# Key blocks built by ScalarE, the third norm written straight into the routed rows, and another order of one iteration of a decoder block

## The edit

- ScalarE builds `kblk` itself, by four copies out of PSUM, each scaled by a column of the head mask, where GpSimd made it with one multiply from a copy `kT`. The four copies stand behind the exponentials of the first attention, between the loading of the silu table and the silu.
- The third norm writes into the routed row (`xrow`, now three buffers), and PE turns it from there; the tile `xn3` and GpSimd's copy of it are gone. ScalarE, not VectorE, copies the turned third norm out of PSUM, ahead of the exponentials of the scores.
- GpSimd does the scatter of tile n-4 first, then `xbo` and `xbout` (two buffers), the copy that keeps the third norm, and last the sum of the rotated keys.
- VectorE mixes the rotation of the queries, the routing of tile d and the weighted sum in `best_and_rotated`. TensorE does the second half of the weighted sum and the queries ahead of the shared gate, and the turning of `p1` ahead of the shared lift.
- In the beginning, TensorE waits for fewer loads, the sine tables come behind the first norm, the sum of Wo is made by VectorE alone, half by half as they land, and the loads of the rest of x and of the cross attention's weights are issued after Wo has landed.

Its core (semaphore lists, the split of `rope` and of `best_groups` into parts, and the drain behind the loop are left out):

```diff
-            sp.dma_start(bo_s[:], bo.partition_broadcast(P)).then_inc(S["w1_in"], 16)
-            sp.dma_start(hmask[:], head_mask).then_inc(S["w1_in"], 16)
-            sp.dma_start(xwk_s[:], xwk[0, :, :]).then_inc(S["w1_in"], 16)
+            sp.dma_start(bo_s[:], bo.partition_broadcast(P)).then_inc(S["w2_in"], 16)
+            sp.dma_start(hmask[:], head_mask).then_inc(S["w2_in"], 16)
+            sp.dma_start(xwk_s[:], xwk[0, :, :]).then_inc(S["w2_in"], 16)
             sp.dma_start(ctxK[:], ctxT[:, 0:P]).then_inc(S["ctxK_in"], 16)
+            sp.wait_ge(S["wo0_in"], 16)
+            sp.wait_ge(S["wo1_in"], 16)
+            sp.dma_start(xwq_s[:], xwq[:, :, 0, :]).then_inc(S["xw_in"], 16)
+            sp.dma_start(xres[:, 2:T, :], x[2 * P:TOK, :].rearrange("(t p) d -> p t d", p=P)).then_inc(S["c1_in"], 16)
+            sp.dma_start(xwv_s[:], xwv).then_inc(S["xw_in"], 16)
+            sp.dma_start(xbout_s[:], xbout.partition_broadcast(P)).then_inc(S["xw_in"], 16)
...
-            wosum_part(pool, "wosumP_step", (WOP, 512, 1, WOP), (WOP, D, 0, WOP + D))
-            pool.wait_ge(S["w1_in"], 112)
-            pool.tensor_tensor(hmask4[:], hmask[:, 0:4], hmask[:, 4:8], op=ALU.add).then_inc(S["hmask4_done"], 1)
-            pool.wait_ge(S["hmask4_done"], 1)
+            pool.wait_ge(S["w2_in"], 48)
+            pool.tensor_tensor(hmask4[:], hmask[:, 0:4], hmask[:, 4:8], op=ALU.add).then_inc(S["vblk_set"], 1)
+            pool.wait_ge(S["vblk_set"], 4)
...
-            def row(t):
+            def token(t):
+
+                if t >= 3:
+                    pool.wait_ge(S[f"scattered{t % 3}"], t // 3 * 16 * TOPK)
+                pool.tensor_copy(xrow[t % 3][:, D:D + 1].bitcast(I32), tokid[:, t:t + 1]).then_inc(S["tok_done"], 1)
+
+            def scatter(t):
 
                 pool.wait_ge(S["xn3_done"], t + 1)
-                if t >= 2:
-                    pool.wait_ge(S[f"scattered{t % 2}"], t // 2 * 16 * TOPK)
-                pool.tensor_copy(xrow[t % 2][:, 0:D], xn3[:]).then_inc(S["row_done"], 1)
-                pool.tensor_copy(xrow[t % 2][:, D:D + 1].bitcast(I32), tokid[:, t:t + 1]).then_inc(S["tok_done"], 1)
-
-            def scatter(t):
-
-                pool.wait_ge(S["row_done"], t + 1)
                 pool.wait_ge(S["tok_done"], t + 1)
                 pool.wait_ge(S["cw_done"], t + 1)
                 pool.wait_ge(S["slots_done"], t + 1)
                 for k in range(TOPK):
-                    pool.indirect_dma_start(routed, bass.IndirectOffsetOnAxis(ap=sloti[t % 2][:, k:k + 1], axis=0),
-                                            xrow[t % 2], None).then_inc(S[f"scattered{t % 2}"], 16)
+                    pool.indirect_dma_start(routed, bass.IndirectOffsetOnAxis(ap=sloti[t % 3][:, k:k + 1], axis=0),
+                                            xrow[t % 3], None).then_inc(S[f"scattered{t % 3}"], 16)
 
             pool.wait_ge(S["bo2_done"], 1)
             next_xbo(0)
 
             def step(n, live):
-                a, b, c, d = n, n - 1, n - 2, n - 3
-                if live(3):
-                    keep(d)
-                    row(d)
-                if live(0):
-                    pool.wait_ge(S["ks_done"], n + 1)
-                    pool.tensor_tensor(kr[:], kr[:], ks[:], op=ALU.add).then_inc(S["ksum_done"], 1)
+                b, d = n - 1, n - 3
+                if live(4):
+                    scatter(n - 4)
                 if more(n):
                     if first(n - 1):
                         pool.wait_ge(S["c1_in"], 176)
                     next_xbo(n + 1)
                 if live(1):
                     next_xbout(b)
-                if live(0):
-                    pool.wait_ge(S["kT_ev"], n + 1)
-                    if not first(n):
-                        pool.wait_ge(S["turned_done"], n)
-                    pool.tensor_tensor(kblk[:].rearrange("p f b h k -> p (f b) h k"),
-                                       kT[:].rearrange("p f (b k) -> p (f b) k", k=SEQ)[:, :, None, :].to_broadcast([P, 4, 4, SEQ]),
-                                       hmask4[:, None, :, None].to_broadcast([P, 4, 4, SEQ]), op=ALU.mult).then_inc(S["kblk_done"], 1)
                 if live(3):
-                    scatter(d)
+                    keep(d)
+                    token(d)
+                pool.wait_ge(S["ks_done"], n + 1)
+                pool.tensor_tensor(kr[:], kr[:], ks[:], op=ALU.add).then_inc(S["ksum_done"], 1)
...
             rsqrt(0, 0)
+            act.preload_act_table_set("silu_and_others")
             next_xn1T(0)
-            act.wait_ge(S["w1_in"], 112)
+            act.wait_ge(S["angle_step"], 7)
+            act.activation(rest, angle, ACT.Abs).then_inc(S["table_step"], 1)
+            act.activation(sinq[:], angle, ACT.Sin).then_inc(S["table_step"], 1)
+            act.activation(nsin[:], angle, ACT.Sin, scale=-1.0).then_inc(S["table_step"], 1)
+            act.wait_ge(S["table_step"], 1)
+            act.activation(cosq[:], rest, ACT.Sin, scale=-1.0, bias=1.5707963267948966).then_inc(S["table_step"], 1)
+            act.preload_act_table_set("natural_log_exp_and_others")
+            act.wait_ge(S["w1_in"], 64)
             next_qkv(0)
...
             def rotated_keys(t):
 
                 act.wait_ge(S["kTp_done"], t + 1)
-                if not first(t):
-                    act.wait_ge(S["kblk_done"], t)
-                act.activation(kT[:].rearrange("p f q -> p (f q)"), B7[:, D:2 * D], ACT.Copy).then_inc(S["kT_ev"], 1)
+                if first(t):
+                    act.wait_ge(S["vblk_set"], 4)
+                else:
+                    act.wait_ge(S["turned_done"], t)
+                for h in range(4):
+                    act.activation(kblk[:].rearrange("p f b h k -> p (f b) h k")[:, :, h, :],
+                                   B7[:, D:2 * D].rearrange("p (f k) -> p f k", k=SEQ), ACT.Copy,
+                                   scale=hmask4[:, h:h + 1]).then_inc(S["kblk_done"], 1)
...
+            def normalised_in(t):
+
+                act.wait_ge(S["xn3Tp_done"], t + 1)
+                if not first(t):
+                    act.wait_ge(S["xn3T_kept"], t)
+                act.activation(xn3T[:], B6[:, 0:D], ACT.Copy).then_inc(S["xn3T_ev"], 1)
...
                 if live(2):
                     probabilities(c, 1)
+                if live(3):
+                    exp_gate(d)
                 if live(1):
                     queries_in(b)
-                    rotated_keys(b)
                 if live(0):
                     for h in range(2):
                         r = slice(SEQ * h, SEQ * h + SEQ)
@@ -674,14 +667,15 @@
                                 act.wait_ge(S["p1Tp_done"], a)
                         act.activation(p1[r, r], B5[r, r], ACT.Exp, bias=nmx1[r, :], scale=ASCALE,
                                        accum_out=sum1[r, :]).then_inc(S["p1_done"], 1)
-                if live(3):
-                    exp_gate(d)
                 if n < 3:
                     rsqrt(0, n + 1)
-                if n == 2:
+                if n == 3:
                     rsqrt_rest()
                 if early(n) is not None:
                     act.preload_act_table_set("silu_and_others")
+                if live(1):
+                    rotated_keys(b)
+                if early(n) is not None:
                     shared_silu(early(n))
                 if first(a):
                     act.wait_ge(S["fold_step"], 3)
@@ -707,6 +701,8 @@
                     less(b)
                 if more(n):
                     next_qkv(n + 1)
+                if live(2):
+                    normalised_in(c)
...
-            wosum_part(dve, "wosumD_step", (0, WOP, 1, 0), (0, WOP // 2, 0, WOP // 2), (0, D, 0, D), (0, D, 0, 2 * D))
-            dve.wait_ge(S["wosumD_step"], 4)
-            dve.wait_ge(S["wosumP_step"], 2)
-            dve.tensor_tensor(wosum[:], prob[:, 0:D], prob[:, WOP:WOP + D], op=ALU.add).then_inc(S["wosum_done"], 1)
-
+            def half_sum(h, buf):
+
+                dve.wait_ge(S[f"wo{h}_in"], 16)
+                for k, w in enumerate((1024, 512, D)):
+                    if k:
+                        dve.wait_ge(S["wosum_step"], 3 * h + k)
+                    dve.tensor_tensor(buf[:, 0:w], buf[:, 0:w], buf[:, w:2 * w], op=ALU.add).then_inc(S["wosum_step"], 1)
+
+            half_sum(0, prob[:])
...
+            def best_and_rotated(n, a, b, c, d):
+
+                cosine, odd, even = rope(B6, qr, qs, b, "qs_done")
+                if more(n) and not first(d):
+                    normalised(0, n + 1)
+                group_maxima(d)
+                best_two(d)
+                turned_sum(c)
+                best_places(d)
+                sum_reciprocal(c)
+                places_float(d)
+                dve.wait_ge(S["q_done"], b + 1)
+                cosine()
+                groups_hot(d)
+                odd()
+                groups_mask(d)
+                even()
+                masked(d)
+                queries_sum(b)
```

(180 more changed lines are left out.)

100 lines of the change are left out of this document (41 added, 59 removed).

## What the kernel has to compute

```python
x = x + attn(_layernorm(x))     # windows of 64 tokens; one key/value head, the "query" is the value
                                # row itself: out = softmax(v k^T / 128) v for all 16 heads, @ Wo + bo
x = x + xattn(_layernorm(x), ctx, pos)   # 32 heads of 8; axial rope on q and k; @ Wout + bout
x = x + ffn(_layernorm(x))      # 16 experts of inner width 176, best 2 of 4 groups, best 4 experts,
                                # weights normalised, plus one shared expert of inner width 352
# rope:  out = [x1*cos - x2*sin, x1*sin + x2*cos]
# ffn:   out = sum_e cw[:, e] * (silu(g_e) * u_e) @ down_e.T  +  shared expert
```

## The kernel as it stood

| what | value |
|---|---|
| time, median of 3 (lowest to highest) | 579.89 us (579.02 to 580.11) |
| the profiled execution's own time | 579.09 us |
| its span | 577.3 us |
| mean granted TensorE clock | 0.958 |
| busy: PE, PEld, DVE, ACT, POOL | 490.5, 377.9, 352.1, 247.5, 271.9 us |
| 90 to 150 us: PE, DVE, ACT, POOL busy | 56.11, 52.93, 34.90, 31.76 of 60.00 us |
| 150 to 250 us: ACT, POOL busy | 57.19, 47.39 of 100.00 us |
| two successive starts of the key-block operation on GpSimd | 214.76 and 232.73 us |
| first score matmul of tile 0 (L1422), of tile 1 | 17.14, 33.32 us |

### One profiled run, no edit

How to read it: one execution, slowest core, us unless ns; L and a number is a source line. 1 busy time by engine, 2 the same in 40 slices (tenths; PEclk the granted TensorE clock), 3 DMA queues, 4 the chain that set the end, 5 groups by cost and what they waited for, 6 DMA issues and landing times. The chain is left out here.

```text
span 577.3 us, 15312 instructions
## 1 busy us (share of the span) xinstructions
PE 490.5 (85%) x4995; PEld 377.9 (65%) x4996; DVE 352.1 (61%) x1276; ACT 247.5 (43%) x700; POOL 271.9 (47%) x270
## 2 busy tenths in 40 slices
PE   0557879999999999999979668999999999999920
PEld 0436657777777777777857555777777777777710
DVE  2765898888988889888896862333333333333325
ACT  2224435665556655556544412343433434343400
POOL 1322125644456444464445351646666665666630
PEclk9997999999999999999988969999999999999975
DMA  7620221223312223122244123778777666666669
GB/s 227 194 97 7 66 68 58 88 77 96 105 58 89 84 90 105 59 88 87 86 140 141 40 79 79 127 142 154 132 119 115 111 109 102 110 107 110 90 140 335
DMA packets 56779, 62.22 MB, mean 108 GB/s; under 512 B 7664, under 2 KB 51088, under 8 KB 56720
## 3 DMA queue, kind: packets, MB, share of 16 engines
q1 hardware_dynamic: 39984, 39.95, 23.4%
q0 software_dynamic: 14448, 19.31, 20.4%
q10 hardware_dynamic: 2288, 2.18, 1.2%
HBM read 33.18 MB, written 28.23 MB: 106 GB/s over the span
## 5 line engine op out<-in xcount | busy, mean ns | idle before, releaser
L1639 PE MATMUL scores<-up_s,xn1T 128*128 x316 | 106.6, 460 | 0.7 <-ACT xn1T L742 0.7
L529 POOL DMA_INDIRECT acc<-yspace,xspace x40 | 62.5, 1562 | 50.8 <-DVE yspace L1224 33.5
L1648 PE MATMUL scores<-down_s,xn2T 88*128 x316 | 82.2, 382 | 0.6 <-ACT xn2T L750 0.6
L1219 DVE TENSOR_TENSOR xn<-xn,scores 128x176 f32<-128x176 f32 x79 | 26.6, 337 | 89.6 <-ACT xn L746 89.6
L529 POOL DMA_INDIRECT acc<-yspace,probT x39 | 60.7, 1557 | 37.9 <-DVE yspace L1224 21.6
L491 POOL TENSOR_TENSOR kr<-kr,ks 128x256 f32<-128x256 f32 x16 | 11.6, 723 | 114.6 <-DVE ks L1122 114.6
L1639 PEld LDWEIGHTS scores<-up_s,xn1T 128*128 128x128 f32 x316 | 53.7, 190 | 17.7 <-issue 0.9
L1648 PEld LDWEIGHTS scores<-down_s,xn2T 88*128 88x128 f32 x316 | 53.7, 190 | 6.2 <-issue 0.8
L750 ACT ACTIVATE xn2T<-scores 88x256 f32<-88x256 f32 x79 | 29.9, 379 | 56.8 <-PE scores L1655 56.8
L746 ACT ACTIVATE xn<-scores 128x176 f32<-128x176 f32 x79 | 25.0, 317 | 64.7 <-PE scores L1639 64.7
L1342 PE MATMUL scores<-xn3T_all,sup_s 128*128 128x128 f32 x360 | 48.4, 288 | 2.7 <-POOL xn3T_all L461 2.7
(11 more groups left out here) (234 smaller groups left out, 1041.9 us busy)
## 6 DMA issues: line engine op xcount, KB each, us to landing
up_s<-in_upw SPq DMA_DIRECT2D x16, 352.0 KB
xspace<-routed SPq DMA_DIRECT2D x40, 136.5 KB
probT<-routed SPq DMA_DIRECT2D x39, 136.5 KB, 2.5
acc<-zeros SPq DMA_DIRECT2D x34, 128.0 KB, 3.0
down_s<-in_downw SPq DMA_DIRECT2D x16, 176.0 KB
routed<-pad SPq DMA_DIRECT2D x17, 136.5 KB, 3.2
xn3T_all<-acc SPq DMA_DIRECT2D x4, 512.0 KB, 6.4
out<-xres SPq DMA_DIRECT2D x4, 512.0 KB, 4.2
```

The costliest lines, as they stand in the source:

```text
L529: pool.indirect_dma_start(acc[k % 2], bass.IndirectOffsetOnAxis(ap=xg[k][:, D:D + 1].bitcast(I32), axis=0), y[k], None, compute_op=ALU.add ...
L1219: dve.tensor_tensor(act_, sil, SB[0][:, INTER:2 * INTER], op=ALU.mult).then_inc(S["a_done"], 1)
L1639: last = pe.matmul(SB[0][:, 0:2 * INTER], xgT[:, h * P:h * P + P], up_s[:, bass.ds(e, 1), h, :].rearrange("p a n -> p (a n)"), start=h == ...
L1648: last = pe.matmul(SB[1 + 2 * (k % 2)][:, 0:D], aT[:, h, :], down_s[:, bass.ds(e, 1), h, :].rearrange("p a n -> p (a n)"), start=h == 0, s ...
```

## On the chip

Change in run time: -2.7%.

The changed kernel takes 563.56 us (561.01 to 564.40, four runs) against 579.64 us for the kernel before; the ratio is 0.9731, 95% interval 0.9696 to 0.9766. That is 16.1 us less, inside the range forecast. The forecast of 569.5 us was 10.4 us less than the time before, and its sum had 11 us. The profiled execution itself took 563.14 us, with a span of 561.2 us.

The account below looks back on a forecast made before the run. The prediction took TensorE, busy 93.91 of 100 us, to bound the loop. It summed 579.9 - 7.5 (loop) - 3.5 (beginning) to about 569 us and predicted 569.5 us, between 560 and 579.

Parts of the forecast that it names:

- TensorE bounds the loop, and only its idle time can come back; about half of 1.1 us: Loop: TensorE is the tightest engine; about half its idle time returns, 0.5 us in each of some 15 iterations, 7.5 us.
- The wait of 0.53 us ahead of turning the queries: Loop, TensorE: 0.53 us idle ahead of the turning of the queries, named as part of what can come back.
- VectorE works through its wait of 1.40 us: Loop: the change lets VectorE work through the 1.40 us in which it waited for the first attention's exponentials.
- GpSimd's multiply off its list buys little: Loop: GpSimd loses the 1.89 us multiply and a copy; it was not the limit, so little gain.
- ScalarE's chain could become the limit, 588 us: Loop: ScalarE's chain releases the scores, 0.8 us more in each of 15 iterations, about 588 us; chance of slower 0.12.
- The beginning gives 3.5 us, with some lost again to late loads: Before the loop: fewer load waits and an earlier Wo sum gain 3.5 us, some lost to late loads of x and weights.
- The sum of 11 us: Whole kernel: the predicted gains, 7.5 us in the loop and 3.5 us in the beginning; expert stage unchanged.
- its term for the steady iteration: Loop: 0.5 us gained in each of some 15 iterations, 7.5 us.

## Looking back

### Why the prediction was right

The main cause of the 16.1 us is the new order of one iteration on TensorE and VectorE. With the key blocks on GpSimd in both kernels, the old order takes 570.97 us and the new one 563.07 us: 7.9 us. The steady iteration goes from 17.78 to 17.21 us, which is 6.3 us in 11 iterations. The beginning is worth about 2.7 us (565.80 us with the old one put back, against 563.07 us).

With the new order, moving the key blocks to ScalarE adds nothing (563.07 us with either engine). With the old order it makes an iteration 0.32 us shorter (17.78 to 17.46 us), so the two gains do not add up: the new order alone gives all that both give together.

With the old order and the key blocks on GpSimd the kernel is still 8.5 us faster than the kernel before, 579.43 us. Less 2.7 us for the beginning, some 5.7 us belong to what neither put back: the way of the third norm, GpSimd's and ScalarE's order, and VectorE's order while the loop fills. No run separates these. The trace shows one place of them, from the first score matmul of tile 1 to that of tile 2: 18.43 us before, and 13.3 to 15.8 us in all nine profiles of the changed kernel and its variants.

Point by point:

- *TensorE bounds the loop, and only its idle time can come back; about half of 1.1 us.* Right in kind, too low in size. It was busy 93.91 of 100 us before and 97.49 after, so with the iterations' 17.96 and 17.21 us its idle time went from 1.09 to 0.43 us. The iteration gained 0.75 us, not 0.5; over 11 steady iterations 8.2 us. The wait of 0.53 us ahead of turning the queries is gone, as said. Most of the rest was one more wait, 0.43 us ahead of the gate matmul for VectorE's copy of the third norm. It is gone too, and the prediction did not name it; but by itself it is worth little, as an iteration with VectorE's copy put back is only 0.10 us longer. Idle time is not the whole account: with the order put back and the key blocks on ScalarE an iteration takes 17.46 us, with TensorE still busy for 97.45 of 100 us.
- *VectorE works through its wait of 1.40 us.* Right: the transposition of the weighted sum, the routing and the rotation now fill it, and VectorE got 0.64 us of slack ahead of the maxima. With the order alone put back, a wait of 1.30 us returns and the kernel takes 569.15 us.
- *GpSimd's multiply off its list buys little.* Right for the changed kernel: with the multiply back on GpSimd and its input copied early it takes 563.07 us, as without. But the reason given, that GpSimd was not the limit, is not enough. While GpSimd multiplies for 1.89 us, some of VectorE's work from SBUF stands still: with ScalarE's copy behind the exponentials and the multiply therefore beside the rotation, a VectorE multiply of 0.17 us took 1.88 us, an iteration 18.45 us and the kernel 580.05 us. The new order does not feel it, if the copy is early. How much of the 0.32 us under the old order is this lock is not shown, as ScalarE's exponentials end later there as well.
- *ScalarE's chain could become the limit, 588 us.* It did not. Its four copies take 1.57 us, and the wait of the scores' weights for the turned queries was 0.44 us before and is 0.50 us after.
- *The beginning gives 3.5 us, with some lost again to late loads.* The size is about right, 2.7 us. The start of tile 1 came forward by 5.7 us, more than said, and more was lost again. The cause of the loss is not shown. In one pair of profiles it lies in iteration 3, 20.24 us instead of 18.50 us, with TensorE at 1.2 GHz from 65 to 70 us, behind 5 us in which it was idle for a third of the time. But another kernel with the new beginning had 18.33 us there.
- *The term that the sum does not have* is the change in the filling and the draining of the loop; it took every iteration as a steady one. With the old beginning put back, the changed loop still reaches tile 4 at 82.85 and 83.25 us in two profiles, 2.4 to 2.8 us ahead of the 85.62 us of the kernel before. From tile 15 to the first expert matmul the kernel went from 69.37 to 67.96 us. With the third norm's copy put back on VectorE this last stretch is again 69.77 us, against 66.4 to 68.0 us in all kernels with ScalarE's copy. That kernel takes 570.03 us, 6 to 7 us more than the changed one, though the steady iteration is only 0.10 us longer (17.31 us). Not all of this is the copy's: in its profile 3.6 us of 8.3 us lie ahead of tile 1, where nothing of the third norm is done yet, and the same code has differed there by 3.1 us from one execution to another.

So the range held, and the main mechanism was the one named. The sum of 11 us fell 5 us short: its term for the steady iteration was too low, 5.5 us in 11 iterations for 8.2 us, and it had no term for the filling and draining.

The new order alone does not give the iteration's whole gain: with the key blocks and the order both put back an iteration still is 17.78 us, not 17.96 us. The 0.18 us between them belong to the third norm's copies and the order of GpSimd and ScalarE together.

### What to carry to other kernels

When one engine is 94% busy, its idle time per iteration says about how much a new order can give: 1.09 us here, of which 0.75 us came back. Look for every wait that makes it up, and for the engine that waits meanwhile, since here filling that engine's wait with work of other tiles gave most of it back. An operation of GpSimd that reads SBUF is to be laid beside VectorE's waits, its reductions and its reads of PSUM, not beside its work on two operands from SBUF: the same multiply cost nothing in one place and 17 us in another. An early start is not carried to the end as it is: of 5.7 us at tile 1 some 2.7 us were left. And before a loss outside the steady loop is laid to an edit, see whether it lies where the edit acts: the same code differed by 3.1 us there.

### What the runs showed of the hardware

- GpSimd's 1.89 us tensor_tensor held a VectorE tensor_tensor of two small SBUF operands for 1.88 us (0.17 us alone), and a conversion of 128x2 values for 0.52 and 0.80 us (0.20 and 0.10 us without it), while the transposition out of PSUM beside it kept its 0.72 us and the small reductions their 0.15 us.
- ScalarE copies 128x256 values out of PSUM with a scale per partition four times in 1.57 us, where GpSimd needs 1.89 us for all four from SBUF, and the one copy ahead of it 0.38 us.
- A GpSimd sum of 0.73 us (the rotated keys) stands beside VectorE's second norm in every kernel; that norm's last operation, 128x256, takes 0.80 us there and 0.41 us elsewhere.
- The same two 128x256 matmuls near 25 us (`u` with `p1T`) took 0.67 us in eight profiles and 1.19 us in two, once between two executions of the same code, though the granted clock was 1.00 around them in the two slow ones as well. The stretch from tile 0 to tile 1 went from 15.67 to 18.80 us with it.
